# A third score bank and later-turned maxima in a fused attention and FFN kernel

**Profile.** The page is one execution under the profiler, slowest core; times in us unless marked ns, Lnnn a source line. Parts: engine busy times, 40 slices in busy tenths (PEclk is TensorE's granted clock), DMA queues, the critical chain, the costliest instruction groups (busy, mean ns, idle before and its releaser), DMA issues.

```text
span 325.0 us, 8585 instructions
## 1 busy us (share of the span) xinstructions
PE 259.2 (80%) x3356; PEld 192.1 (59%) x3362; DVE 231.7 (71%) x681; ACT 184.0 (57%) x296; POOL 129.3 (40%) x215
## 2 busy tenths in 40 slices
PE   0673749789789699889979978997787887998994
PEld 0552527567566476566657657665555655676773
DVE  5271764849667967876786698778899865879771
ACT  3160562788376537645663763763444657675872
POOL 8401306734203350710350170059638531785440
PEclk9998765987999999999999999999799989999998
DMA  8946995956551421341153034015100000011112
GB/s 244 220 132 168 329 227 143 272 120 180 151 133 37 134 76 42 83 135 47 30 142 94 5 100 130 3 43 146 46 8 6 2 3 2 16 50 33 50 48 67
DMA packets 25656, 31.70 MB, mean 98 GB/s; under 512 B 3120, under 2 KB 21808, under 8 KB 25136
## 3 DMA queue, kind: packets, MB, share of 16 engines
q1 hardware_dynamic: 24512, 30.16, 34.2%
q10 hardware_dynamic: 1104, 0.98, 1.0%
HBM read 16.79 MB, written 3.15 MB: 61 GB/s over the span
## 4 chain that ended last, share of the span: by engine, by line
PE 42%; DVE 24%; DMA 13%; ACT 12%; issue 4%; SPq 3%; POOL 1%; ACTq 1%; DVEq 0%; POOLq 0%
PE psum L450 7%; DMA q_aug<-nm_rows 7%; PE psum L555 6%; DVE neg_max L1096 5%; ACT probs L774 4%; PE psum L463 4%; PE psum L512 4%; DMA q_aug<-in_L_ffn_w_dram 3%; PE psum L671 3%; DVE neg_max L1094 3%; PE psum L693 3%; PE psum L439 2%; PE psum L683 2%; ACT q_split L735 2%; PE psum L564 2%
## 5 line engine op out<-in xcount | busy, mean ns | idle before, releaser
L774 ACT ACTIVATE probs<-psum 128x512 f32<-128x512 f32 x128 | 71.4, 596 | 57.6 <-PE psum L512 39.8
L1094 DVE TENSOR_REDUCE neg_max<-psum 128x3 f32<-128x192 f32 x128 | 44.5, 348 | 40.4 <-PE psum L488 39.7
L1096 DVE TENSOR_REDUCE neg_max<-psum 128x2 f32<-128x320 f32 x128 | 61.3, 479 | 0.0
L962 POOL TENSOR_TENSOR q_split<-wq_both,q_split 64x1024 bf16<-64x1024 f32 x7 | 14.9, 2124 | 101.8 <-ACT q_split L747 101.8
L512 PE MATMUL psum<-q_aug,k_aug 121*128 121x128 bf16 x384 | 42.9, 227 | 11.8 <-DMA q_aug<-nm_rows 5.1
L512 PEld LDWEIGHTS psum<-q_aug,k_aug 121*128 121x128 bf16 x384 | 26.9, 101 | 25.6 <-ACT probs L774 11.8
L483 PE MATMUL psum<-k_aug,q_aug 118*128 118x64 bf16 x128 | 26.1, 204 | 15.3 <-DVE neg_max L1096 8.3
L450 PE MATMUL psum<-act_t,wq_both 128*128 128x256 f32 x128 | 34.1, 407 | 3.1 <-ACT act_t L728 2.5
L488 PE MATMUL psum<-k_aug,q_aug 118*128 118x160 bf16 x128 | 31.0, 243 | 0.0
L486 PE MATMUL psum<-k_aug,q_aug 118*128 118x160 bf16 x128 | 31.0, 243 | 0.0
L483 PEld LDWEIGHTS psum<-k_aug,q_aug 118*128 118x128 bf16 x128 | 13.0, 102 | 27.3 <-DVE neg_max L1096 13.7
(11 more groups left out here) (122 smaller groups left out, 555.8 us busy)
## 6 DMA issues: line engine op xcount, KB each, us to landing
q_aug<-q_split SPq DMA_DIRECT2D x48, 128.0 KB
k_aug<-k_split SPq DMA_DIRECT2D x48, 92.0 KB
q_aug<-in_q_const_dram SPq DMA_DIRECT2D x3, 1280.0 KB, 10.9
k_aug<-in_k_const_dram SPq DMA_DIRECT2D x3, 920.0 KB, 14.4
ctx_in<-in_ctx_dram SPq DMA_DIRECT2D x8, 256.0 KB, 3.8
q_aug<-in_L_ffn_w_dram SPq DMA_DIRECT2D x2, 1024.0 KB, 9.8
out_dram<-k_aug SPq DMA_DIRECT2D x16, 128.0 KB, 1.7
v_stage<-v_scratch SPq DMA_DIRECT2D x8, 192.0 KB
```

Source lines behind the costliest of these rows:

```text
L774: nc.scalar.activation(probs[:, t % 2, grp, :], bank_t[grp % 2], ACT.Exp).then_inc(exp_done, 1)
L1094: nc.vector.tensor_reduce(neg_max[:, 0:3, hk:hk + 1], bank[:, 0:192].rearrange("p (a b) -> p a b", a=3), AX.X, ALU.max, negate=True)
L1096: nc.vector.tensor_reduce(neg_max[:, 3:5, hk:hk + 1], bank[:, 192:512].rearrange("p (a b) -> p a b", a=2), AX.X, ALU.max, negate=True).the ...
```

**Starting point.**

- time, median of 3 runs: 326.34 us (325.86 to 327.35)
- the profiled execution's own time: 326.87 us
- its span: 325.0 us
- granted TensorE clock, mean: 0.945
- TensorE matmul busy: 259.2 us, 80%
- TensorE weight load busy: 192.1 us, 59%
- VectorE busy: 231.7 us, 71%
- ScalarE busy: 184.0 us, 57%
- GpSimd busy: 129.3 us, 40%
- DMA: 31.70 MB, mean 98 GB/s

**Computes.**

```python
def _attend(q, k, v):                       # 32 query heads, 8 key heads, D = 8, T = 128
    rel = pos[None, :] - pos[:, None]
    bias = concat([slopes * rel, slopes * rel], -1)
    mask = concat([(-rel >= 0) & (-rel < 64), (-rel >= 0) & (-rel < 32)], -1)
    scores = einsum('bhqd,bhkd->bhqk', q, k) / sqrt(D) + bias
    return einsum('bhqk,bhkd->bhqd', softmax(where(mask, scores, -inf)), v)

def _bitlinear(x, w):
    rms = rsqrt(max(mean(w * w), EPS))
    w_quant = clip(round(w * rms), -1, 1) / rms
    scale = 127.0 / max(max(abs(x), axis=-1), EPS)
    x_quant = clip(round(x * scale), -128, 127) / scale
    return einsum('bsd,fd->bsf', x_quant, w_quant)

x = x + attention(layernorm(x), ctx) @ Wo   # q from concat(ctx, x), k and v from each
x = x + _bitlinear(gelu(_bitlinear(layernorm(x), w1)), w2)
```

**Change tried.** Scores: heads 2 and 5 of a sequence go to the query bank or the key bank, whichever the half step does not project into; sequence 0 keeps two banks. Where the first half step of a pair has query projections, the heads are issued one place earlier. The turned maxima of s-1 are taken in the next half step, behind heads 0 to 2. The activation transposes of a pair go one to the end of the half step before and one to place 0, and the normalisation goes before them. The transposed scores' groups are arranged anew, with the same matmuls. The first pair's keys and queries are sent for one sequence at a time; ScalarE issues the weights and the second tables; the weights' squares, scales, clamps, rounding and transposes come later. In the FFN the last group's maxima are taken tile by tile and step 3's first matmul comes earlier.

```diff
+        def score_bank(s, hk):
+            if s == 0:
+                return bank_s[hk % 2]
+            return (bank_s[0], bank_s[1], bank_q if s % 2 == 0 else bank_k)[hk % 3]
...
+        HEADS = ({0: (0,), 1: (1, 2), 2: (3,), 3: (4,), 4: (5,), 5: (6,), 6: (7,)}, {k: (k,) for k in range(8)})
-        WEIGHT_STEPS = {(2, 1): {6: 0, 9: 1}, (3, 0): {5: 2, 8: 3}}
+        WEIGHT_STEPS = {(2, 1): {8: 0, 10: 1}, (3, 0): {8: 2, 10: 3}}
... # SyncE, first_pair
-                key_pieces(0)
+                sp.wait_ge(k_parts, 1)
+                first_pieces(0, False, range(NCOMB))
                 sp.wait_ge(q_high, 1)
-                query_pieces(0, [r for r in range(NCOMB) if Q_PART[r] == 0])
+                first_pieces(0, True, [r for r in range(NCOMB) if Q_PART[r] == 0])
...
+                first_pieces(1, True, range(NCOMB))
+                first_pieces(1, False, range(NCOMB))
                 load_ctx(2)
                 store_v(0)
-                sp.dma_start(w1_raw...)
-                sp.dma_start(w2_raw...)
                 load_v(0)
-                query_table(1)
-                key_table(1)
... # TensorE, scores
-                wait(pe, s_max, 8 * s + hk - 1)
-                out = bank_s[hk % 2]
+                if s == 0:
+                    wait(pe, s_max, hk - 1)
+                elif hk < 2:
+                    wait(pe, s_max, 8 * s + hk - 1)
+                elif hk > 2:
+                    wait(pe, s_max, 8 * s + hk - 2)
+                elif s % 2 == 0:
+                    wait(pe, q_rest_s, min(s // 2 + 2, NPAIR))
+                else:
+                    wait(pe, v_out, min((s + 3) // 2, NPAIR))
+                    if s == NB - 1:
+                        pe.wait_ge(xq_t_out, 1)
+                out = score_bank(s, hk)
... # TensorE, body
+                        if pair == 0:
+                            pe.wait_ge(half_moved, 32 * NCOMB)
...
-                        if k < 8 and has_s:
-                            scores(k, s)
+                        if has_s:
+                            for hk in HEADS[u].get(k, ()):
+                                scores(hk, s)
+                        if k == 0 and u == 0 and 0 < J < NPAIR:
+                            transposes(1, J)
+                        if s == NB and k == 0:
+                            maxima(s - 1, J)
                         if k == 1 and has_v:
                             for n in range(3):
                                 values(n, pv)
+                        if k == 1 and 0 <= s - 1 < NB - 1:
+                            maxima(s - 1, J)
                         if u == 0 and has_a:
-                            if k in (2, 3):
+                            if k in (2, 3) and J == 0:
                                 transposes(k - 2, J)
...
-                    if has_s:
-                        maxima(s, J)
+                    if u == 1 and J + 1 < NPAIR:
+                        transposes(0, J + 1)
... # ScalarE, body
+                        if u == 0 and 0 < J < NPAIR and k == 1:
+                            empty_transposes(J, 1)
+                        if 0 <= s - 1 < NB and k == 1:
+                            max_rows(s - 1)
-                        if (J, u, k) == (1, 1, 11):
+                        if (J, u, k) == (2, 0, 4):
                             act.wait_ge(w12_in, 32)
...
-                    if has_s:
-                        max_rows(s)
+                    if u == 1 and J + 1 < NPAIR:
+                        empty_transposes(J + 1, 0)
                     at = (J, u)
+                    if at == (0, 1):
+                        act.wait_ge(half_moved, 32 * NCOMB)
+                        act.dma_start(w1_raw...)
+                        act.dma_start(w2_raw...)
+                    if at == (1, 0):
+                        act.dma_start(q_aug[DATA_ROWS:P, 1]..., qc_d)
+                        act.dma_start(k_aug[DATA_ROWS:P, 1]..., kc_d)
... # VectorE, FFN
+            def last_largest(n):
+                dve.wait_ge(xn2_tile, n - NB + 5)
+                ins = nc.vector.tensor_reduce(ffn_s[:, 0, n:n + 1], xn2[:, n % 4, :], AX.X, ALU.max, apply_absolute_value=True)
...
             def extra(i):
-                if i == 7:
-                    floor_of(3)
+                if 4 <= i < 8:
+                    last_largest(NB - 8 + i)
```

More of the change, by code:

```diff
@@ L344, in key_pieces, with first_pieces @@
                                  k_split[:, K_PART[r]].rearrange("p b x -> p (b x)")).then_inc(k_moved[slot], 16)
+            def first_pieces(b, queries, rows):
+                for r in rows:
+                    if queries:
+                        ins = sp.dma_start(q_aug[data_rows(r), 0, :, b].rearrange("d h i x -> d h (i x)"),
+                                           q_split[:, Q_PART[r], NI * b:NI * b + NI].rearrange("p n g q -> p (n g q)"))
+                    else:
+                        ins = sp.dma_start(k_aug[data_rows(r), 0, :, b], k_split[:, K_PART[r], b])
+                    ins.then_inc(half_moved if b == 0 else q_moved[0] if queries else k_moved[0], 16)
             def store_v(J):
@@ L374, in first_pair @@
                 sp.dma_start(x_all[:, 4:6, :], x_d[4:6].rearrange("b t d -> t b d")).then_inc(x_third, 16)
-                key_pieces(0)
+                sp.wait_ge(k_parts, 1)
+                first_pieces(0, False, range(NCOMB))
                 sp.wait_ge(q_high, 1)
-                query_pieces(0, [r for r in range(NCOMB) if Q_PART[r] == 0])
+                first_pieces(0, True, [r for r in range(NCOMB) if Q_PART[r] == 0])
                 sp.wait_ge(q_mid, 1)
-                query_pieces(0, [r for r in range(NCOMB) if Q_PART[r] == 1])
+                first_pieces(0, True, [r for r in range(NCOMB) if Q_PART[r] == 1])
                 sp.wait_ge(q_parts, 1)
-                query_pieces(0, [r for r in range(NCOMB) if Q_PART[r] == 2])
+                first_pieces(0, True, [r for r in range(NCOMB) if Q_PART[r] == 2])
+                first_pieces(1, True, range(NCOMB))
+                first_pieces(1, False, range(NCOMB))
                 load_ctx(2)
                 store_v(0)
[L384 to L387, removed]
                 load_v(0)
-                query_table(1)
-                key_table(1)
             def body(J):
@@ L505, in scores_t @@
                 rows = slice(0, ALL_ROWS)
-                head_a = 2 * (grp // 2)
+                first = 4 * (grp // 4)
                 def queries(hk, i):
                     return q_tile(rows, t, hk, i)
[L511 to L518, removed]
-                else:
[L520 to L532, removed]
@@ L535, in _ @@
-            PIECES = [(0, 0, 1, 0), (0, 1, 2, 0), (0, 2, 3, 0), (0, 3, 1, 1), (1, 0, 2, 1), (1, 1, 3, 1),
-                      (1, 2, 0, 2), (1, 3, 2, 3), (1, 3, 3, 4)]
+                if grp % 4 < 3:
+                    for n in range(4):
+                        hk, i = first + (4 * (grp % 4) + n) // 3, 1 + (4 * (grp % 4) + n) % 3
+                        mm = pe.matmul(out[:, P * n:P * n + P], k_row(rows, t, hk)[:, UNIT * (i - 1):UNIT * (i + 1)],
+                                       queries(hk, i), start=True, stop=True)
+                else:
+                    for two in range(2):
+                        for e in range(2):
+                            for src in range(2):
+                                at, hk = 64 * e + 32 * src, first + 2 * two + e
+                                pe.matmul(out[at:at + 32, P * two:P * two + P],
+                                          k_row(rows, t, hk)[:, BLK * src:BLK * src + BLK], queries(hk, 0),
+                                          start=True, stop=True, tile_position=(0, at))
+                    for two in range(2):
+                        for quad in range(4):
+                            hk, i = first + 2 * two + quad % 2, 2 + quad // 2
+                            left = LEFT[i - 2]
+                            mm = pe.matmul(out[32 * quad:32 * quad + 32, P * (2 + two):P * (3 + two)],
+                                           k_row(rows, t, hk)[:, left:left + BLK], queries(hk, i), start=True, stop=True,
+                                           tile_position=(0, 32 * quad))
@@ L538, in values, with place @@
+                mm.then_inc(st_done, 1)
+            PIECES = [(1, 0), (2, 0), (3, 0), (1, 1), (2, 1), (3, 1), (0, 2), (2, 3), (3, 4)]
+            def place(c, i, kind):
+                if kind < 2:
+                    n = 3 * (2 * (c % 2) + kind) + i - 1
+                    return 4 * (c // 2) + n // 4, n % 4
+                return 4 * (c // 2) + 3, c % 2 + (2 if kind > 2 else 0)
             def values(n, t):
@@ L546, in values @@
                     wait(pe, x1_ready, t)
-                grp, col, i, kind = PIECES[n]
+                i, kind = PIECES[n]
                 for c in range(4):
-                    mov = probs[:, b, 2 * c + grp, P * col:P * col + P].rearrange("p (g q) -> p g q", g=G)
```

(74 more changed lines are left out.)

34 lines of the change are left out of this document (20 added, 14 removed).

**After the run.** The edit cost 8.4% of the run time.

The kernel became slower: 353.4 us (352.4 to 355.5, four runs) against 326.1 us, a ratio of 1.084 (95% interval 1.080 to 1.089). The profiled execution's span is 350.6 us, 325.0 before.

A forecast was written before the change was run, and what follows sets the result against it. TensorE was taken to set the order from pair 2 to the end of attention, with 24.5 us the floor of a pair. 8.5 + 1 + 2 + 1 - 2 = 10.5 us saved, so 316 us; range 307 to 324 us.

The forecast's parts named there:

- the price of the moved work on ScalarE: Prologue: ScalarE waits for the first half pair before emptying the second pair's transposes, which costs 2 us back.
- The loop's gain: Pairs 3 to 7: 1.7 us saved a pair from three TensorE waits, 8.5 us; last half steps perhaps 1 more.
- Prologue and first steps: Start: weight load off the first step's path gives 3 to 4 us, ScalarE's wait costs 2; early rows perhaps 2.
- The transposes go ahead at no price: Loop: activation transposes go ahead of the projections by part of a half step, against a 1.8 us wait in three pairs.
- 0.5 to 0.7 us remain: Loop: of 2.3 us of waits a pair this much stays, as eight exponentials meet fewer score heads among transposed scores.
- The row transfer takes 2.35 us undisturbed and fits in the 5 us to its reader: Behind the turned maxima: it fits undisturbed; under heavy DMA traffic 6.40 and 8.07 us, perhaps 2 us over two early places.
- The FFN part gives about 1 us: FFN: taking the maximum by tile gives about 1 us.
- The way to the other side: Every half step waits 1 us for late rows, start loses 4 us to held ScalarE: 331 us; chance of slower 0.11.

**Why the prediction was wrong.**

Forecast were 316 us and a gain; measured were 353.4 us, 27 us above the kernel before. **The main cause is the work that the change moved to other places: the activation transposes with their emptying and normalisation, the start, and the weight chain. It is not the third bank or the late maxima by themselves.** Putting the transposes, their emptying and the normalisation back alone brought 353.4 to 341.1 us; putting back the start, the weight chain, the places of the second pair's query and key work and ScalarE's order of query and key parts too brought 327.2 us, level with the kernel before (ratio 1.001, 0.996 to 1.006), with late maxima, third bank and FFN part all still in. Most of the loss shows as waits for ScalarE: TensorE's for ScalarE were 15.6 us before, 39.2 with the change and 21.5 when only banks, late maxima and FFN part were left; its waits for the rows of maxima were 5.1, 19.4 and 11.3. No run moved ScalarE's instructions alone, so the shares of the two are not separated.

The step of the forecast that failed most is the price of the moved work on ScalarE: 2 us for one wait at the start and nothing for the rest, where 23 us were lost by the time that ScalarE copied sequence 4's maxima (135.9 us instead of 113.0). Up to there TensorE's waits for ScalarE rose from 7.9 to 28.2 us. The loop's gain failed too: from sequence 4 to 15 it lost 4.6 us.

- *Prologue and first steps: 3 to 4 us from the weights' load, 2 lost to ScalarE's wait for the half pair, 2 to the rows.* ScalarE stood in the wait for the first half pair's transfers until 29.8 us and emptied the second transposed tile only at 31.1 us; TensorE waited 7.7 us for it. The copy of sequence 0's maxima came at 51.3 us instead of 45.4, and from there to sequence 4's copy 84.7 us passed instead of 67.5. I had priced one of ScalarE's new waits and read over two others in the diff: the four roundings of weights ahead of the exponentials of half step (2, 1), for which TensorE waited 3.1 us, and the normalisation among the exponentials of (2, 1) and (3, 1), whose layer norm factors were not there (ScalarE waited 1.82 and 6.41 us). Taking VectorE's statistics earlier cut TensorE's 5.8 us wait for the exponentials behind the second of them to at most 1.8 us, and the step from sequence 3 to 4 from 22.0 to 17.9, though the whole kernel then still took 351.8 us.
- *The transposes go ahead at no price.* They brought the normalisation among the exponentials with them, and putting both back was worth 12.3 us. The forecast named it as a gain, a wait for an emptied bank less.
- *The loop gains 1.7 us a pair, 8.5 in all, since TensorE's waits for the split maxima, the score banks and the emptied bank go, and 24.5 us of work are the floor.* The first two went, as said; the third stayed (2.2 us in three pairs, 1.8 before). But three pairs then took 28.5, 29.4 and 30.7 us instead of 27.7, and with only banks and late maxima left a pair took 27.4 on average. The work did not stay the same either: at full clock it fell to 23.6 us with the third bank and the regrouped scores (24.5 with the late maxima alone), and the time did not follow. The forecast's 26.0 us a pair (27.7 less 1.7) leave TensorE 1.5 us of idle time; in the kernel with only banks and late maxima 3.6 to 3.9 remain (27.3 to 27.5 us less 23.6 to 23.7), more than the 3.2 of before. The term "0.5 to 0.7 us remain" was mis-sized because the freed time met the next waits: for rows, exponentials and the turned output.
- *The row transfer takes 2.35 us undisturbed and fits in the 5 us to its reader.* Mis-sized: 2.35 us is the transfer at the end, where hardly another runs. In the loop's first half steps, beside key pieces, context and value loads, it took 4.95 and 5.71 us, and TensorE waited for it 6.0 us in three pairs. Still the late maxima are not by themselves what lost the time: alone on the kernel before they cost 7 us (334.0 us), with the third bank beside them and the residual ahead of the split nothing, and taking them out of the whole change made it 363.1 us.
- *The FFN part gives about 1 us.* From the last rows to the end 64.2 us passed instead of 66.2, so this held; with the late maxima alone it stayed at 66.3.
- *The way to the other side, 331 us, by late rows and the held ScalarE.* Both were seen, neither at its size.

How the 13.9 us between 341.1 and 327.2 divide among the parts undone there stays open. In the two profiled executions, 16.1 us apart, 6.4 lie before the first copy of maxima, 6.0 from there to sequence 4, and 4.3 behind it, of which 3.1 are TensorE's busy time at a lower granted clock (0.95 and 0.98). The first are mostly the start: with the transposes alone put back, TensorE waited 10.1 us there for the bank that the held ScalarE empties. The start undone by itself had gained nothing, 353.8 us. Open is also how the 12.3 us divide among the normalisation, the two transposes sharing a bank, and TensorE's work that no longer stood between the turned maxima and their reader.

**What to carry to other kernels.**

Before work is moved half a step earlier, look at what each engine finds next in its queue: an instruction that must wait holds everything behind it, also what is ready. Price the wait of every moved instruction from the stretch where its producer is latest, here the first pairs, and not from the settled loop. And a buffer that takes one wait away is worth only what the next wait leaves: here the waits for the split and the score banks fell from 18.0 to 5.3 us, those for rows, exponentials and the turned output rose from 10.9 to 26.6, and nothing was gained.

**What the runs showed of the hardware.**

TensorE's granted clock fell with its waits. The mean went from 0.945 to 0.906; with the two levels of 1.2 and 2.4 GHz this is about 36 us at the lower one before (0.055 x 2 x 325.0) and 66 us after (0.094 x 2 x 350.6). One fall lies in the 5.82 us wait of half step (3, 1): the granted clock was 1.00 from 118.0 to 124.3 us and 0.50 from 130.5 to 134.0, and the eight small matmuls there took 0.41 us where the same eight had taken 0.30 us ten microseconds earlier. TensorE's whole busy time rose by only 3.2 us, but its work at full clock had become less. Against the kernel with only banks, late maxima and FFN part, which has the same matmuls (mean clock 0.936, 258.1 us busy, span 326.7 us), it rose by 4.3 us of 23.9: the lower clock adds to the loss but isn't most of it. In the kernel with the maxima put back, whose waits were longer still, the mean was 0.871 and the busy time 269.3 us.

A transfer of 24 KB of rows took 2.31 and 2.35 us with hardly another beside it, 4.95 to 5.71 us beside context, key and value loads, and 7.54 us beside a table and the first pieces.
